# First attention of a four-layer kernel: output transposes, their reading and the residual add moved to later slots

## The diff under test

On TensorE the transposes of unit u-2 are issued in slot 3, ahead of the output products, and no longer in slot 2. VectorE takes them in slot 0 of the next unit, behind that slot's reduction. GpSimd adds them one unit later. The lists of VectorE and GpSimd are one unit longer for that; the instructions and their number stay the same.

```diff
@@ TensorE, l0_pe_slot
-                    if j == 2 and is_unit(u - 2):
+                    if j == 3 and is_unit(u - 2):
                         l0_outputs(u - 2)
                     if j == 3 and is_unit(u - 1):
                         l0_outputs_t(u - 1)
@@ GpSimd
-                for u in range(FIRST_UNIT, UNITS + 2):
+                for u in range(FIRST_UNIT, UNITS + 3):
...
-                    if is_unit(u - 2):
-                        l0_add(u - 2)
+                    if is_unit(u - 3):
+                        l0_add(u - 3)
@@ VectorE, l0_dve_slot
-                    if j == 3 and is_unit(u - 2):
-                        l0_take(u - 2)
+                    if j == 0 and is_unit(u - 3):
+                        l0_take(u - 3)
...
-                for s in range(4 * FIRST_UNIT, 4 * (UNITS + 2)):
+                for s in range(4 * FIRST_UNIT, 4 * (UNITS + 3)):
```

## What the kernel has to compute

```python
def _L0_cond_ref(x, mask, Wq, Wk, Wv, b):
    ...
    Q, K, V = (proj(Wq), proj(Wk), proj(Wv))
    att = jnp.einsum('bhqd,bhkd->bhqk', Q, K) * (1.0 / math.sqrt(Dh))
    att = att + b[0]
    m = mask[:, None, None, :]
    att = att * m + (1.0 - m) * NEG_INF
    att = jax.nn.softmax(att, axis=-1)
    y = jnp.einsum('bhqk,bhkd->bhqd', att, V)
    ...
x = x + _L0_cond_ref(x, cond_2048, L0_cond_Wq, L0_cond_Wk, L0_cond_Wv, L0_cond_b)
x = x + _L1_cond_ref(cond_2048, x, ...)   # GRU over 128 steps
x = x + _L2_cond_ref(cond_2048, cond_2048, x, ...)   # RK4 over 128 steps
x = x + _L3_cond_ref(x, cond_2048[:, None, :], ...)   # second attention
```

## The kernel as it stood

| what | value |
| --- | --- |
| median of three executions | 1255.8 us (1241.71 to 1255.94) |
| profiled execution | 1251.28 us, span 1249.5 us |
| PE, DVE, ACT, POOL busy over the span | 83%, 81%, 62%, 36% |
| 180 to 220 us: busy PE, DVE, ACT, POOL | 33.55, 31.99, 31.90, 25.30 of 40 us |
| granted TensorE clock, 60 to 100 us; 100 to 300 us | 0.70; 1.00 |
| one reduction L1128, mean | 688 ns |
| one key or query product L423 (200 to 300 us), mean | 407 ns |
| 200 to 300 us: units copied by L758 | 24 |

### Its profile

How to read it: one execution, slowest core, us unless ns; L and a number is a source line. 1 busy time by engine, 2 the same in 40 slices (tenths; PEclk the granted TensorE clock), 3 DMA queues, 4 the chain that set the end, 5 groups by cost and what they waited for, 6 DMA issues and landing times.

```text
span 1249.5 us, 58404 instructions
## 1 busy us (share of the span) xinstructions
PE 1038.5 (83%) x20209; PEld 792.1 (63%) x20209; DVE 1006.2 (81%) x5919; ACT 775.9 (62%) x4134; POOL 454.1 (36%) x1232
## 2 busy tenths in 40 slices
PE   1898888888997888888888888888888877999997
PEld 0344444443447777777777777777777774777775
DVE  0767888787238999999999999999999935888884
ACT  1567888887235665666666656666666524888874
POOL 2436666654502322222223222222232214455450
PEclk9969999999695555555555555555555557999997
DMA  8100000000000000000000000000000000000000
GB/s 315 24 2 2 2 2 2 2 2 2 1 0 3 0 0 0 0 0 0 0 0 0 0 0 0 0 0 0 0 0 0 1 1 1 10 13 13 8 13 14
DMA packets 10855, 13.48 MB, mean 11 GB/s; under 512 B 6037, under 2 KB 8729, under 8 KB 10649
## 3 DMA queue, kind: packets, MB, share of 16 engines
q1 hardware_dynamic: 10792, 12.67, 2.9%
HBM read 10.57 MB, written 2.10 MB: 10 GB/s over the span
## 4 chain that ended last, share of the span: by engine, by line
DVE 44%; PE 27%; ACT 16%; issue 10%; POOL 1%; DMA 1%; SPq 1%; DVEq 0%; ACTq 0%; POOLq 0%
DVE bank L1184 17%; PE bank L460 6%; DVE stage_base L1184 6%; DVE tanh_lo L1215 5%; DVE cubic L1184 4%; PE bank L527 3%; DVE q_state L1184 3%; PE bank L439 3%; ACT probs_t L895 3%; ACT bank L818 3%; DVE negmax L1128 3%; ACT tanh_hi L817 2%; ACT probs_t L753 2%; PE bank L668 2%; PE bank L680 2%
## 5 line engine op out<-in xcount | busy, mean ns | idle before, releaser
L544 PE MATMUL bank<-tanh_hi,coupling_parts 128*128 128x16 f16 x6144 | 250.4, 176 | 99.9 <-ACT tanh_hi L817 81.3
L544 PEld LDWEIGHTS bank<-tanh_hi,coupling_parts 128*128 128x128 bf16 x6144 | 203.9, 105 | 142.0 <-ACT tanh_hi L817 118.5
L817 ACT ACTIVATE tanh_hi<-bank 128x32 f16<-128x32 f32 x512 | 100.9, 197 | 245.8 <-DVE bank L1184 245.8
L1128 DVE TENSOR_REDUCE negmax<-bank 128x2 f32<-128x512 f32 x256 | 170.5, 688 | 69.0 <-PE bank L439 68.0
L558 PE MATMUL bank<-h_split,w_hh_parts 128*128 128x16 f16 x4608 | 205.5, 174 | 2.4 <-DVE h_split L1211 2.3
L558 PEld LDWEIGHTS bank<-h_split,w_hh_parts 128*128 128x128 bf16 x4608 | 177.5, 105 | 4.3 <-DVE h_split L1211 2.7
L1053 POOL TENSOR_TENSOR p_pairs<-p_terms 128x32 f32<-128x32 f32 x127 | 31.8, 251 | 399.7 <-ACT p_terms L829 399.7
L753 ACT ACTIVATE probs_t<-bank 128x512 f32<-128x512 f32 x256 | 149.0, 601 | 24.3 <-PE bank L444 23.2
L560 PE MATMUL bank<-h_split,w_hh 128*128 128x16 f16 x1536 | 154.1, 174 | 0.0
L550 PE MATMUL bank<-tanh_lo,coupling 128*128 128x16 f16 x2048 | 130.7, 174 | 0.6
L1084 POOL TENSOR_TENSOR qk_rstd<-qk_mean,minus_half 128x32 f32<-128x32 f32 x16 | 86.8, 5428 | 97.6 <-DVE qk_mean L1349 97.6
(11 more groups left out here) (168 smaller groups left out, 2768.4 us busy)
## 6 DMA issues: line engine op xcount, KB each, us to landing
mask_rows<-in_cond_rows_dram SPq DMA_DIRECT2D x4, 512.0 KB, 8.3
SEQ<-in_x_seq_dram SPq DMA_DIRECT2D x1, 2048.0 KB, 15.2
out_dram<-v_batch SPq DMA_DIRECT2D x16, 128.0 KB, 1.7
cand_all<-in_x_cbn_dram SPq DMA_DIRECT2D x3, 512.0 KB, 8.5
w_hh_sb<-in_w_hh_dram SPq DMA_DIRECT2D x1, 768.0 KB
w_ih_sb<-in_w_ih_dram SPq DMA_DIRECT2D x1, 768.0 KB
w_qkv_sb<-in_w_qkv_dram SPq DMA_DIRECT2D x1, 768.0 KB
cand_all<-in_x_cbn_dram SPq DMA_DIRECT2D x2, 256.0 KB, 4.5
```

What stands on the lines that cost most here:

```text
L544: mm(bank[s % 2][:, m * B:(m + 1) * B], coupling_parts[:, part, k, m * 128:(m + 1) * 128], tanh_hi[:, s % 2, k * B:(k + 1) * B], start=(pa ...
L817: activation(tanh_hi[:, s % 2], q_psum(s), ACT.Tanh).then_inc(tanh_hi_ready, 1)
L1128: nc.vector.tensor_reduce(negmax0[:, u % 2, :, j], bank[i % 3][:].rearrange("p (c k) -> p c k", c=KC), AXIS_X, ALU.max, negate=True).then_ ...
```

## Measured

Change in run time: +8.9%.

The changed kernel takes 1359.83 us (median of six, 1349.04 to 1362.09) against 1247.65 us before (six runs): a ratio of 1.0887, with a 95% interval of 1.0827 to 1.0946. That is 112 us slower, nearly all of it in the first attention. The first product of the next stage (line 516) starts at 325.0 us in the trace before and at 421.2 us after, 96.2 us later; the two profiled executions, 1251.28 and 1349.04 us, differ by 97.8 us.

A forecast was written before the change was run, and what follows sets the result against it. It took the first attention as a ring of TensorE, VectorE and ScalarE, about 4.1 us a unit, none full. Four units at -0.05, +0.2, +0.2, +0.2 us gave about +0.14 us each, some 8 us over 60: 1262 us, range 1243 to 1275.

The forecast's parts named there:

- the output transposes would no longer wait for VectorE's sum of the maximum rows: First attention, TensorE: moved to slot 3, the transposes find the sum long finished; their 20.1 us in 41 waits goes.
- The strongest other way: Take finds VectorE early, transposes fill the wait for ScalarE's copy: half to all of 20 us back, about 1240 us.
- the maximum rows would wait for the take: TensorE slot 1: maximum rows, now at 203.61, could not start before the 0.45 us take ends near 204.4.
- the sign of the forecast: Slightly slower, some 8 us; chances: faster by over 2% 0.05, within 2% 0.88, slower by over 2% 0.07.
- the dense product (keys, queries or values for a later batch) would then lie behind the wait: Three in four units: 0.41 us behind the maximum rows, no longer hidden ahead of the old wait; +0.2 us each.
- 0.14 us a unit: First attention: mean over four units of -0.05, +0.2, +0.2 and +0.2 us; some 8 us over 60 units.
- every other piece of TensorE's work keeps its duration: First attention: rows' products 0.28 us, two slots of scores about 0.3 us each, transposes about 0.35 us; no clock term.
- Its chain from 204.4 us: One unit, from the take's end through TensorE's work to the output products: 205.7 to 205.8, against 205.70 before.
- 8 us on top of the median: Whole kernel: about +0.14 us a unit over 60 units of the first attention, for a forecast of 1262 us.

## Afterwards

### Why the prediction missed

The forecast was 1262 us, 1243 to 1275; the measured time is 1359.83 us. The main cause of the 112 us is TensorE's clock, and what pulled it down is the new place of VectorE's take, its reading of the transposed outputs out of PSUM bank 7: it stands behind a reduction, and TensorE's maximum rows, which go to the same bank, wait for it. With the take alone moved, the kernel took 1377.25 us; with the take put ahead of that reduction, 1231.83 us. With the changed order kept, and one useless product a unit put into TensorE's wait, it took 1271.09 us at a granted clock of 1.00. The changed kernel had a mean clock of 0.63 between 100 and 300 us. Measured beside the kernel before (1242.12 us in those runs), the change stands at 1.0887 and the change with the added product at 1.0227: three quarters of the 8.9% come and go with the clock, and what is left, 29 us, is the changed order at full clock. (A unit is 0.6 us longer then, 38 us over 64 units, but the kernel before has a stretch at half clock of its own, 63 to 87 us, which the one with the added product has not.) The added product itself costs nothing that shows: a unit takes 4.76 us with it, and 4.78 us without it where the changed kernel is at full clock.

The steps of the prediction, one by one:

- That the output transposes would no longer wait for VectorE's sum of the maximum rows: right. The 20.1 us are gone in the trace after. Moved alone, the transposes gave 7 us (1234.68 against 1242.12): the output products behind them then waited 17.4 us, and not 10.2 us, for ScalarE's copy of the key or query product. The strongest other way, half to all of the 20 us back, is what that part does alone in kind, but with 7 us and not 10 to 20.
- That the maximum rows would wait for the take, which ends some 1.1 us after the reduction begins: right, and the sign of the forecast hangs on it. In one unit at full clock the reduction begins at 205.61, the take ends at 206.66, and the rows start at 206.82 after 1.01 us of idle time.
- That the dense product (keys, queries or values for a later batch) would then lie behind the wait and cost 0.2 us a unit: right in kind, too small. The 0.41 us is the mean of one matmul instruction, and a key product is two of them; one takes from 202.03 to 202.67 us in the changed kernel, so about 0.63 us. Its copy slid with it, and ahead of the output products a second gap of 0.57 to 0.61 us stands, behind the value product too, for which the prediction named no wait. At full clock, from one unit's maximum rows to the next, a unit without a dense product takes 4.07 us before and 3.95 us after, one with a key product 4.21 and 5.06, with a query product 4.07 and 5.06, with a value product 4.28 and 5.03. So the three grow by 0.75 to 0.99 us where 0.2 was forecast. The forecast was 0.14 us a unit; it is 0.6 us (4.78 against 4.16).
- That every other piece of TensorE's work keeps its duration: this is the step that failed. The sum took each matmul's duration from the kernel before, at a granted clock of 1.00, as if a new wait only added its own length, and gave the clock no term and no reason for having none. The 16 output products take 1.07 us at full clock and 1.93 us at half. At half clock four units of the changed kernel take 26.2 us (maximum rows at 75.41 and 101.58), at full clock 19.1 us. The profile before held the warning: from 65 to 85 us its clock was 0.50, and two units there took 13.1 us (67.14 to 80.24), 6.6 us each against 4.17 us. A forecast that moves TensorE's idle time in a kernel with such a stretch needs that as a rival with a price: 2.4 us a unit, so up to 150 us over 64 units. The range had no room for it.

Two slips in the sum are too small to matter. Its chain from 204.4 us adds up to 205.6 us and not to 205.7 to 205.8, and 8 us on top of the median of 1255.8 us or of the profiled 1251.28 us is 1264 or 1259 us, not 1262.

How the two kernels came out of the half clock shows the difference. The kernel before, in windows of 5 us:

```profile
75.00:80.00 5.00, 4.97 (x32) 0.50 0.02 3
80.00:85.00 5.00, 5.00 (x40) 0.50 0.00 0
85.00:90.00 5.00, 4.36 (x52) 0.81 0.00 0
90.00:95.00 5.00, 4.39 (x59) 1.00 0.02 3
```

and the maximum rows of two units of the changed kernel at half clock:

```profile
82.27 0.37 PE L450 MATMUL bank<-identity,negmax_pad 128*128 128x128 f16 x2 [0.81 <-DVE y_sb L1141]
...
89.11 0.37 PE L450 MATMUL bank<-identity,negmax_pad 128*128 128x128 f16 x2 [0.39 <-DVE y_sb L1141]
```

At half clock the old order has almost no gap, because TensorE is then the slowest engine: it was busy for 19.94 of the 20 us from 65 to 85, and the full clock followed. The new order keeps a gap of 0.4 to 0.8 us even there, in 6 of the 8 units from 66 to 116 us: TensorE's own work takes longer, but in those units not long enough to cover the reduction (0.69 us) and the take behind it. By the durations of its scores products TensorE came back to full clock eight times between 120 and 395 us: six times for 3 to 6 us, and for long from about 195 to 232 and from about 362 to 393 us. That the order with this gap holds the clock down, and that work put into the gap frees it, is shown by the runs. What exactly in it counts, the length of the gap, the number of gaps or the work left out, no run here separates. One gap a unit is not enough by itself: with the take ahead of the reduction TensorE still waits up to 0.8 us ahead of the output products, and with the added product there are two, of about 0.2 and 0.6 us, both kernels at a clock of 1.00. Why the clock came back, and went, at just those times is not explained.

The section "A second HAM failure mode: psum-queue depth-cycling" of the page "TensorE: Matmul & The Clock Gate" in the Trainium skill tells of the same kind of loss: short idle times of TensorE between groups of matmuls, often enough, make its clock swing between full and half, and the throughput pays. The trace agrees: gaps of 0.4 to 1.0 us in most units, and a clock between 0.50 and 1.00 from 60 to 400 us.

### What to carry to other kernels

Where TensorE's granted clock was at half anywhere in a stage, price a new TensorE wait twice: its length, and the matmuls of the stage at half clock, taken from that stretch. When a consumer moves to a later slot, look for who waits for its buffer, and put it ahead of the slot's long operation if its input is there already; here that order alone was worth 9.8% of the kernel. A wait that was removed is only won as far as the next input of the same engine comes earlier too: 20 us of wait gave 7 to 10 us.

### What the runs showed of the hardware

- More matmuls made the kernel faster: 64 added float32 products in the idle gaps took it from 1359.83 to 1271.09 us (1.0887 to 1.0227 of the kernel before).
- The fall does not need one long stall. In the changed kernel TensorE was idle for 1.02 us before 53.01 and 0.57 us before 55.41, and the output products that began at 55.41 already took 1.93 us and not 1.07 us, at a granted clock of 0.50; the stall of 3.68 us came after that, at 57.9 to 61.55 us. The fall near 393 us came behind the same two gaps:

```profile
390.80 0.27 PE L450 MATMUL bank<-identity,negmax_pad 128*128 128x128 f16 x2 [1.02 <-DVE y_sb L1141]
...
393.19 1.94 PE L460 MATMUL bank<-probs_t,v_batch 128*32 128x256 f32 x16 [0.57 <-ACT probs_t L753]
```

- The granted clock of a window is not to be trusted early in a trace. With the transposes alone moved it reads 1.00 from 60 to 84 us, while the scores products there take 0.39 to 0.42 us, against 0.26 to 0.28 us later at full clock. Durations of one kind of product settle it.
- A busy TensorE can sit at half clock for long: in the kernel with the take alone moved it was busy for 37.8 of 40 us at 0.50, while the one with the added products was busy for 34.6 of 40 us at 1.00. The busy share alone does not tell the clock.
